# A two-layer adaLN block: seams between stages, the state products of the state-space layer, and who adds four residuals

**Profiler page.** How to read it: one execution, slowest core, us unless ns; L and a number is a source line. 1 busy time by engine, 2 the same in 40 slices (tenths; PEclk the granted TensorE clock), 3 DMA queues, 4 the chain that set the end, 5 groups by cost and what they waited for, 6 DMA issues and landing times. The chain is left out here.

```text
span 1137.1 us, 26886 instructions
## 1 busy us (share of the span) xinstructions
PE 949.5 (84%) x9021; PEld 616.3 (54%) x9021; DVE 823.2 (72%) x2067; ACT 700.7 (62%) x1463; POOL 456.7 (40%) x531
## 2 busy tenths in 40 slices
PE   4675699999999999998778899974867768999993
PEld 2242233344344343343455687874655557999991
DVE  5888889999999998987666555556585865644444
ACT  4685277777788787776464566664602646666660
POOL 5807121223322112221657755561200176775441
PEclk9886599999999999998788999996968766999997
DMA  7235212111111100000212322639065233342216
GB/s 215 79 113 185 93 31 73 41 39 40 54 50 47 42 30 30 2 21 20 73 57 60 90 80 72 194 91 298 2 151 167 65 97 100 82 107 72 64 54 228
DMA packets 102430, 96.90 MB, mean 85 GB/s; under 512 B 15181, under 2 KB 85672, under 8 KB 102296
## 3 DMA queue, kind: packets, MB, share of 16 engines
q1 hardware_dynamic: 88120, 75.16, 22.9%
q0 software_dynamic: 8640, 17.84, 4.6%
q10 hardware_dynamic: 5536, 2.18, 0.7%
HBM read 60.05 MB, written 34.82 MB: 83 GB/s over the span
## 5 line engine op out<-in xcount | busy, mean ns | idle before, releaser
L570 DVE TENSOR_REDUCE part<-sps 128x2 f32<-128x1024 f32 (+2 forms) x307 | 327.6, 1114 | 27.3 <-PE sps L558 15.3
L1122 ACT ACTIVATE prob<-tpa 128x1024 f32<-128x1024 f32 (+1 forms) x208 | 192.8, 927 | 51.0 <-PE tpa L1068 49.1
L917 POOL TENSOR_SCALAR_AFFINE_SELECT prob<-prob 128x512 f32<-128x512 f32 x128 | 81.3, 647 | 314.8 <-ACT prob L1122 314.8
L2038 POOL DMA_INDIRECT yk<-yo,place x142 | 144.8, 1020 | 106.8 <-ACT yo L2067 88.2
L1088 PE MATMUL ops<-prob,vs 128*32 128x512 f32 (+3 forms) x1536 | 159.1, 502 | 0.3 <-POOL prob L917 0.3
L664 POOL DMA_INDIRECT xg<-pair,slot x128 | 125.8, 983 | 81.3 <-DVE slot L1649 43.1
L1122 ACT ACTIVATE prob<-tpb 128x512 f32<-128x512 f32 (+1 forms) x224 | 126.8, 566 | 38.7 <-PE tpb L1068 38.6
L551 PE MATMUL sps<-pair 48*128 48x512 bf16 (+2 forms) x734 | 132.7, 338 | 12.6 <-DVE part L570 8.0
L2157 PE MATMUL banks<-xT,y 128*128 128x128 f32 x852 | 109.3, 279 | 1.7 <-issue 0.6
L2095 DVE COPY place<-xt 128x1 uint32<-128x1 uint32 x142 | 21.7, 153 | 116.7 <-ACT esg L2061 77.7
L2157 PEld LDWEIGHTS banks<-xT,y 128*128 128x128 f32 x852 | 103.2, 196 | 2.8 <-issue 2.0
(11 more groups left out here) (417 smaller groups left out, 1864.4 us busy)
## 6 DMA issues: line engine op xcount, KB each, us to landing
xt<-xg SPq DMA_DIRECT2D x142, 65.0 KB, 1.9
qk<-term SPq DMA_DIRECT2D x24, 256.0 KB, 2.5
pair<-qk SPq DMA_DIRECT2D x64, 96.0 KB
arena<-kpad SPq DMA_DIRECT2D x6, 1024.0 KB, 11.9
powers<-powr SPq DMA_DIRECT2D x8, 516.0 KB, 5.5
pair<-powers SPq DMA_DIRECT2D x8, 516.0 KB
pair<-qk SPq DMA_DIRECT2D x64, 64.0 KB
pair<-yk SPq DMA_DIRECT2D x8, 512.0 KB, 6.9
```

What stands on the lines that cost most here:

```text
L570: return nc.vector.tensor_reduce(to, src, AX.X, ALU.max, negate=True)
L917: nc.gpsimd.affine_select(out=blk, in_=blk, pattern=[[0, HQ], [1, P]], compare_op=ALU.is_ge, fill=0.0, base=0, channel_multiplier=-1).then ...
L1122: nc.scalar.activation(prob[:, at:at + len(units), 0:n], slot_of(t, m)[:, :, 0:n], ACT.Exp, scale=float(HD) ** -0.5).then_inc(exp_done, 1)
L2038: nc.gpsimd.indirect_dma_start(out=d.yk, out_offset=bass.IndirectOffsetOnAxis(ap=place[:, u:u + 1], axis=0), in_=yo[u][:], in_offset=None) ...
```

**Timings so far.**

| what | value |
|---|---|
| median of 3 runs | 1135.78 us (1134.93 to 1143.26) |
| profiled execution, span | 1137.1 us |
| TensorE matmul busy | 949.5 us (84%), 9021 instructions |
| VectorE busy | 823.2 us (72%) |
| ScalarE busy | 700.7 us (62%) |
| GpSimd busy | 456.7 us (40%) |
| state-space core | about 777 to 870 us of the span |

**Reference program.**

```python
h = layernorm(x) * (1 + ca) + sa
u = swapaxes(h @ in_W.T + in_b, 1, 2)          # in channels x time
dtA = A * exp(log_dt)                          # 128 channels x 32 complex states
k = 2 * einsum('hn,hnl->hl', Ceff, exp(dtA * arange(L))).real
y = irfft(rfft(u, 2 * L) * rfft(k, 2 * L))[:L] + u * D_skip   # causal convolution, L = 1024
y = gelu(y); z = glu_W @ y + glu_b; y = a * sigmoid(g)        # a, g: the halves of z
x = x + ga * (y @ out_W.T + out_b + h)         # h here is the residual of the convolution
```

**Patch.** Semaphores of a stage are cleared as ranges of neighbouring numbers, at the first of the callbacks; the blocks of the front, the attention, layer 0 and the state-space core end without GpSimd's drain; the stores of the convolution kernel at the end of the front are shared by SyncE and ScalarE, and its zeros are stored earlier. In `s4_core`, `states` takes the channel rows of `u_all` as weights and both parts (real and imaginary) as 64 moving columns, and VectorE turns the result back in 32x32 blocks. The last batch is normalised by VectorE alone, its square root ahead of four copies on ScalarE. GpSimd takes the first four of the eight residuals with their additions into x, two of them after `h_c` is done.

```diff
+def clear_held(nc, phase, beside_attention):
+    clearers = (nc.sync, nc.gpsimd) if beside_attention else (nc.sync, nc.vector, nc.scalar, nc.tensor, nc.gpsimd)
...
+    for k, numbers in enumerate(ends):
+        clearers[k % len(clearers)].sem_clear(numbers)
+    phase.held.clear()
...
-    phase.callback(clearers[s.num % len(clearers)].sem_clear, s)
+    phase.held.append(s.num)
+    phase.callback(clear_held, nc, phase, beside_attention)
...
-        with nc.Block() as block:
+        with nc.Block(no_gpsimd_drain=True) as block:
...
+                s4.zeros_kept(sp)
                 for s in range(NS):
                     store(s)
...
-                s4.kernel_kept(sp)
+                s4.kernel_kept(sp, 0, GI // 2)
...
+                s4.kernel_kept(act, GI // 2, GI)
...
-        with nc.Block() as block:
+        with nc.Block(no_gpsimd_drain=layer == 0) as block:
...
                     src = bank[:, n % 4, 0:2 * GI * NT].rearrange("p (x t) -> p x t", t=TPB)
                     dst = s_all[:, :, n * GI:(n + 1) * GI].rearrange("p t g a b -> p (g a b) t")
-                    v.tensor_copy(dst, src).then_inc(s_out, 1)
+                    v.transpose(dst, src).then_inc(s_out, 1)
...
+                dve.wait_ge(shifted, NB)
+                for t in range((NB - 1) * TPB, NB * TPB):
+                    ins = v.tensor_scalar(h[:, t, :], w.x[:, t, :], w.rstd[:, t:t + 1], shift[:, t:t + 1], ALU.mult, ALU.add)
+                    if t % 4 == 3:
+                        ins.then_inc(last_normed, 1)
...
                 for n in range(NI):
                     states_out(n)
-                    if n % 2 == 1:
-                        residual(n // 2)
...
-                for s in range(NI // 2):
-                    into_x(s)
-                for s in range(NI // 2, 2 * NB):
+                for s in range(ON_POOL, 2 * NB):
                     residual(s)
                     ins = into_x(s)
...
-                for b in range(NB):
+                for b in range(NB - 1):
                     pool.wait_ge(shifted, b + 1)
...
+                link = Chain(pool, x_added)
+                pool.wait_ge(modr_set, 1)
+                for s in range(ON_POOL):
+                    b = s // 2
+                    if s == EARLY:
+                        pool.wait_ge(hc_done, 4)
+                    pool.wait_ge(tr_done, s + 1)
+                    hs, xs = h[:, 4 * s:4 * s + 4, :], w.x[:, 4 * s:4 * s + 4, :]
+                    link(nc.gpsimd.tensor_tensor(hs, hs, w.moda[:, 1, b:b + 1, :].to_broadcast([P, 4, C]), ALU.mult))
+                    link(nc.gpsimd.tensor_tensor(hs, hs, w.moda[:, 0, b:b + 1, :].to_broadcast([P, 4, C]), ALU.add))
+                    link(nc.gpsimd.tensor_tensor(xs, xs, hs, ALU.add))
...
-                    turned(TURNED[b], TURNED[b + 1])
-                    root(b)
-                    norm(b)
+                    if b + 1 < NB:
+                        turned(TURNED[b], TURNED[b + 1])
+                        root(b)
+                        norm(b)
+                    else:
+                        root(b)
+                        turned(TURNED[b], TURNED[b + 1])
...
                     for g in range(GI):
-                        for a in range(2):
-                            at = (2 * g + a) * NT
-                            for c in range(CG):
-                                r = slice(c * NSTATE, (c + 1) * NSTATE)
-                                ins = nc.tensor.matmul(bank[r, n % 4, at:at + NT], vr[:, n, a, g, r], u_all[:, (n * GI + g) * CG + c, :],
-                                                       start=True, stop=True, skip_group_check=True, tile_position=(0, c * NSTATE))
+                        for c in range(CG):
+                            r = slice(c * NT, (c + 1) * NT)
+                            of = bank[r, n % 4, g * 2 * NSTATE:(g + 1) * 2 * NSTATE].rearrange("p (a s) -> p a s", a=2)
+                            ins = nc.tensor.matmul(of, u_all[:, (n * GI + g) * CG + c, :], vr[:, n, :, g, c * NSTATE:(c + 1) * NSTATE],
+                                                   start=True, stop=True, skip_group_check=True, tile_position=(0, c * NT))
```

More of the change, by code:

```diff
@@ L43, in wait_before, with __init__ @@
     eng.wait_ge(sem, reg)
+class Phase(ExitStack):
+    def __init__(self):
+        super().__init__()
+        self.held = []
+def clear_held(nc, phase, beside_attention):
+    clearers = (nc.sync, nc.gpsimd) if beside_attention else (nc.sync, nc.vector, nc.scalar, nc.tensor, nc.gpsimd)
+    first = None
+    ends = []
+    for n in sorted(phase.held):
+        if first is None:
+            first, last = n, n
+        elif n == last + 1:
+            last = n
+        else:
+            ends.append(range(first, last + 1))
+            first, last = n, n
+    if first is not None:
+        ends.append(range(first, last + 1))
+    for k, numbers in enumerate(ends):
+        clearers[k % len(clearers)].sem_clear(numbers)
+    phase.held.clear()
 def semaphore_of(nc, phase, name, beside_attention=False):
     s = phase.enter_context(nc.semaphore(name))
-    clearers = (nc.sync, nc.gpsimd) if beside_attention else (nc.sync, nc.gpsimd, nc.vector, nc.scalar, nc.tensor)
-    phase.callback(clearers[s.num % len(clearers)].sem_clear, s)
+    phase.held.append(s.num)
+    phase.callback(clear_held, nc, phase, beside_attention)
     return s
@@ L110, in front_phase @@
 def front_phase(nc, w, d, m):
-    with ExitStack() as ctx:
+    with Phase() as ctx:
         sb = lambda n, s, t=F32: ctx.enter_context(nc.sbuf_tensor(n, s, t))
@@ L2466, in powers_kept, with zeros_kept, kernel_kept @@
         sp.dma_start(d.powers[:, :, groups(n), :], powr[:, :, groups(n), :]).then_inc(p_kept, 16)
-    def kernel_kept(sp):
+    def zeros_kept(sp):
         sp.wait_ge(zeroed, 1)
         sp.dma_start(d.kpad[:, 0:P], zk).then_inc(k_kept, 16)
-        sp.wait_ge(k_out, NI)
-        for g in range(GI):
-            sp.dma_start(d.kpad.rearrange("(n g c) l -> g c n l", g=GI, c=CG)[g, :, :, P:2 * P],
+    def kernel_kept(eng, first, last):
+        eng.wait_ge(k_out, NI)
+        for g in range(first, last):
+            eng.dma_start(d.kpad.rearrange("(n g c) l -> g c n l", g=GI, c=CG)[g, :, :, P:2 * P],
                          k_all[g * NSTATE:g * NSTATE + CG, :, :]).then_inc(k_kept, 16)
@@ L2647, in s4_parameter_parts @@
     made.loads, made.coefficient_loads, made.rates, made.gpsimd = loads, coefficient_loads, rates, gpsimd
-    made.stored_behind, made.powers_kept, made.kernel_kept = stored_behind, powers_kept, kernel_kept
+    made.stored_behind, made.powers_kept, made.kernel_kept, made.zeros_kept = stored_behind, powers_kept, kernel_kept, zeros_kept
     made.coefficient_columns, made.weights, made.tensor, made.scalar = coefficient_columns, weights, tensor, scalar
@@ L2687, in s4_core @@
         i_step, r_step = sem("i_step"), sem("r_step4")
-        pool_normed = sem("pool_normed")
+        EARLY, ON_POOL = 2, 4
+        pool_normed, last_normed = sem("pool_normed"), sem("last_normed")
+        modr_set, x_added = sem("modr_set"), sem("x_added")
         TURNED = [0, 7, 9, 12, 2 * NI]
@@ L2735, in residual @@
                     dve.wait_ge(tr_done, s + 1)
+                    dve.wait_ge(modr_set, 1)
                     hs = h[:, 4 * s:4 * s + 4, :]
@@ L2760, in _ @@
                         statistics(dve, b + 1)
+                dve.wait_ge(shifted, NB)
[3 more added lines that the diff above has]
+                        ins.then_inc(last_normed, 1)
                 link(v.tensor_tensor(w.moda[:, 0], w.moda[:, 0], m.outb[:].rearrange("p (o c) -> p o c", o=1).to_broadcast([P, NB, C]), ALU.add))
                 v.tensor_tensor(w.moda[:, 0], w.moda[:, 0], w.gate[:, 2], ALU.mult)
-                link(v.tensor_tensor(w.moda[:, 1], w.moda[:, 1], w.gate[:, 2], ALU.mult))
+                v.tensor_tensor(w.moda[:, 1], w.moda[:, 1], w.gate[:, 2], ALU.mult).then_inc(modr_set, 1)
                 for n in range(NI):
                     states_out(n)
-                    if n % 2 == 1:
-                        residual(n // 2)
                 dve.wait_ge(s_out, NI)
@@ L2805, in _ @@
             def _(pool):
-                for b in range(NB):
+                for b in range(NB - 1):
                     pool.wait_ge(shifted, b + 1)
-                    if b == NB - 1:
-                        pool.wait_ge(x_done, 2 * NB)
                     for t in range(b * TPB + 4, (b + 1) * TPB):
@@ L2823, in norm @@
                     act.wait_ge(shifted, b + 1)
-                    if b == NB - 1:
-                        act.wait_ge(x_done, 2 * NB)
                     for t in range(b * TPB, b * TPB + 4):
@@ L2871, in transpose @@
                 def transpose(s):
-                    pe.wait_ge(*((norm_done, s // 2 + 1), (pool_normed, s // 2 + 1))[s % 2])
+                    if s < 2 * NB - 2:
+                        pe.wait_ge(*((norm_done, s // 2 + 1), (pool_normed, s // 2 + 1))[s % 2])
```

(8 more changed lines are left out.)

**After the run.** Change in run time: -1.5%.

| | before | after |
|---|---|---|
| median, 4 runs each | 1135.97 us (1134.93 to 1143.26) | 1123.32 us (1119.77 to 1125.85) |
| profiled execution, span | 1137.1 us | 1124.4 us |
| TensorE matmul busy | 949.5 us, 9021 instructions | 952.0 us, 8765 instructions |
| GpSimd busy | 456.7 us | 471.8 us |

The ratio of the runs is 0.9846, with a 95% interval of 0.9806 to 0.9886; the medians differ by 12.65 us, the spans of the two profiled executions by 12.7 us.

What follows compares the result with a forecast made beforehand. The prediction took short single-file stretches, mostly around the state-space block, to set the time. Its savings, 1.8 + 2.3 + 1.6 + 4.2 + 0.8 = 10.7 us, led to 1125 us, range 1118 to 1132.

Steps and rivals of the forecast that it cites:

- State products: State-space core: 256 products over 64 columns instead of 512 over 32 need half the instructions, saving 4.2 us (3.9 to 4.9).
- All of it moves up: Core after the last state product: matrix reloads, local products and the 15.76 us state part ending the stage all come sooner.
- Residuals on GpSimd hide: State-space core: VectorE's transposes and the residuals on GpSimd should run hidden beside the matrix reloads and products; no time given.
- Seam behind layer 0: Entry to the state-space stage: range clears and no drain cut SyncE's 3.87 us gap to some 1.5, saving 2.3 us.
- Front: End of the front: ScalarE takes two of SyncE's four stores (3.59 us), barrier about 1.8 us sooner, surviving the attention.
- The seams behind the attention and behind the core: The two other stage boundaries: 0.8 us saved at each, an estimate scaled from the one into the state-space stage.
- The last batch normalised by VectorE: State-space core: normalising the last batch on VectorE gives about 0.8 us, because TensorE is still projecting the batch before.
- The strongest rival: Core: transposes scattering 32-byte pieces cost over 2 us each, contend with GpSimd's residuals, delay the recurrence; 1148 us, slower 0.06.

**Why the prediction came near, and which of its steps were off.**

The prediction of 1125 us, with a range of 1118 to 1132, holds the measured 1123.32 us. Its sum was 10.7 us; the medians differ by 12.65. The larger of its chances, 0.49, was for a change within 1%; it came to 1.5%, which had 0.45. The main cause of the outcome has two halves of about equal size: with the seams between stages changed alone the kernel took 0.9908 of the time before, with the state-space core changed alone 0.9921. In the core it is the halved number of state products, whose stretch went from 11.86 to 5.69 us. At the seams it is mostly GpSimd's drain behind layer 0 and the shared stores at the end of the front, 2.8 and 2.4 of the 7.4 us that the traces show for the four seams.

That the total came so near is in part luck. Between the two profiles the products and the seam behind layer 0 gave more than forecast, and the front and the last batch less. Another 2.6 us (1.7 inside layer 0, 0.9 from layer 1 on) came where the forecast has no term. Over eight profiled kernels with the same work there, layer 0 up to its last expert products took 207.2 to 210.8 us and layer 1 265.6 to 268.0, so both lie within scatter.

**State products, forecast 4.2 us, too small.** The forecast read the idle gaps in the row of 512 short products as waits for instructions, and halved the number of products. The mechanism was right: the stretch was paced by the supply of instructions. With the real and the imaginary part in separate products again, all else as changed, it took 12.9 us in place of 5.69, and the core 93.8 us, as before (93.4). The page's row of the instruction queue, before and after, fits:

```profile
q8 instruction: 76, 1.25, 0.5%
q8 instruction: 74, 1.21, 0.5%
```

That is 16.4 KB in a packet, and 512 TensorE instructions fewer (256 products and their weight loads) took two packets fewer; with the products split it is 76 again. The times of the packets tie them to the gaps. In the kernel before they started at 819.2, 822.7 and 826.2 us, and the products went on at 821.6, 825.0 and 828.5. In the changed kernel they started at 813.7 and 817.4, and TensorE went on at 816.1 and 819.8. So each gap ended 2.3 to 2.5 us after one packet. What sets the 3.5 us between two packets isn't shown. The Trainium skill states the size of such a block in "Runtime: NRT & Kernel Launch", section "Instruction fetch mechanics": instructions come in blocks of 16 KiB, 256 of them; the trace agrees with 128 products and their 128 weight loads between two gaps. The section also calls the cost of crossing such a block mostly hidden; here a gap was 1.8 to 2.5 us in the kernels with 512 products, and the measurement decides. The size of the saving was off because a product over 64 columns was put at 27 ns, in proportion to its columns. It took 15.2 ns, against 9.9 for 32 columns, so that of the 5.69 us TensorE was busy for 4.07, where the forecast had 7 to 8. The products gave 6.2 us, and by as much the state part, the products that add the states' effect, came sooner after the first state product (25.4 us in place of 31.6). The recurrence came 7.3 us sooner, as four residuals had left VectorE too.

**"All of it moves up": not quite.** The recurrence was 13.6 us ahead, the state part 12.5 and layer 1 only 11.8. The forecast let all that follows the state products move up with them. The state part waits for matrices whose reload starts at the last state product, so what VectorE gained beyond the products ended there. The rest went in the state part (16.36 us in place of 15.76) and in waits of the GELUs for their stores (up to 2.66 us in place of 2.09). The state part took 14.75 to 16.36 us over the eight profiles, so that loss need not belong to the change.

**Residuals on GpSimd hide: true, and they add nothing.** The forecast put the work moved to GpSimd beside the path. With the four residuals back on VectorE the recurrence started 3.8 us later, but the state part only 0.7 us, and the stage ended no later (86.7 us against 87.6). Side by side the two engines slow each other: VectorE's operation went from 0.69 to 1.65 us and GpSimd's from 1.28 to 1.60 us. The Trainium skill, "SBUF — State Buffer", section "SBUF: two separate sides", has a VectorE operation with two SBUF inputs and a GpSimd operation that reads SBUF exclude each other at a shared pair of ports, each for its whole length. The trace agrees in part. Operations on two SBUF tensors stretch, while five transposes out of PSUM took 2.50 us with GpSimd busy beside the first two or so, and three took 1.60 us without it. But one operation of each engine began every 1.68 us, less than the 1.97 us (0.69 + 1.28) of one after the other, so here they did not exclude each other for their whole length.

**Seam behind layer 0, forecast 2.3 us, too small; the drain was not singled out.** The gap on SyncE, from its last load of layer 0 to its next issue, fell from 3.87 to 0.65 us, and the core's first work came 3.6 us sooner after the last expert products. With the drains put back alone the gap is 3.44 us, with the single clears alone 1.43. The forecast left 1.5 us for a seam with neither; 0.65 us was left.

**Front, forecast 1.8 us; its path through the attention stays open.** The forecast halved the 3.59 us of four stores and let the gain pass through the attention. Two stores on each of two engines took 1.1 us, so the seam gave 2.4 us, all by the shared stores. In this pair of executions only 0.7 us of lead was left where layer 0 begins. But from the first attention product to there it took 429.8 to 435.2 us over eight profiled kernels whose compute engines run the same instructions in that stretch, so one pair can't show what the attention does with 1.4 us. With the seams changed alone at least 7.6 us of the whole were gained, so the front's part is not simply lost.

**The seams behind the attention and behind the core, 0.8 us each:** 0.6 and 0.8 measured. **The last batch normalised by VectorE, 0.8 us:** 0.3. In the kernel before, TensorE waited only about this long for GpSimd's part of that batch, being busy until shortly before with the batch ahead and with ScalarE's part of this one:

```profile
812.21 1.16 PE L2876 MATMUL s_banks<-flip,y 128*128 128x128 f32 x8 [0.33 <-POOL y L2811]
```

**The strongest rival**, transposes of over 2 us each that delay the recurrence, did not come about: about 0.5 us each.

**What to carry to other kernels.**

Where many short products stand in a row and idle gaps "by issue" recur after the same number of instructions, count instructions, not columns: merging two small products into one wider one can halve the stretch though the arithmetic is the same, as here from 11.9 to 5.7 us. A seam between stages can be priced from the last load issued before it to the first issue behind it, and a drain and single semaphore clears should be undone one at a time, for their shares differ from seam to seam. Work moved to a neighbouring engine frees only what its old engine was holding up: look first at what else the next step waits for.

**What the runs showed that was not expected.**

GpSimd's drain cost 2.8 us behind layer 0, where SyncE's last load came 5.5 us after GpSimd's last scatter had ended (761.89 and 767.34 in the kernel with the drains back), and nothing that shows behind the attention, although GpSimd had issued scatters shortly before that too. What the drain waits for isn't shown by these runs.

TensorE's cost of a product with 128x32 weights was not in proportion to its moving columns: 9.9 ns for 32 and 15.2 ns for 64, each in the first, unbroken piece of its stretch, both at a granted clock of 1.00.

The attention stage differed by 5.4 us between executions of the same instructions (429.8 to 435.2 us, to the first VectorE work of layer 0), close to half of the effect studied here. The two longest, 434.9 and 435.2 us, clear semaphores one by one on SyncE and GpSimd at its start, but so does the kernel before with 431.0 us; the cause stays open.
